# Last two channel norms by chunk pairs with centred values left in PSUM, and expert weights of image 1 picked during image 0

## The diff under test

- `channel_norm` now works in 7 units of one chunk of w=0 and the same chunk of w=1 (2 x 448 columns), and one unit of the class columns. TensorE applies the centring matrix, and the centred values stay in PSUM (three pairs of banks); ScalarE squares them from there and VectorE multiplies them from there, in four quarters of 64 partitions x 448. The subtraction on VectorE is gone. The variance is made by four products of 64 rows to 64 columns, into one pair of banks.
- In cn1 VectorE sums each unit over its columns right after writing it; the router adds these partial sums, and its two long sums are gone. It gets a table load on ScalarE.
- `router` picks W1 for w=0 alone, `experts` picks W2 for w=0 ahead of its first down product; the 16 W1 and 32 W2 picks of w=1 are put behind the evictions of steps 0 to 3.
- `experts` reads the up products' input in place (GpSimd's copy is gone). All loops of these stages are unrolled.
- cn2 adds the residual and stores by units (448 KB a store in place of 224 KB).

The diff, cut to its core (most removed lines, which stand in the kernel above, are left out):

```diff
-def channel_norm(nc, name, src, con, finish, product=None, after_product=None, on_pool=None, out_dma=None, setup=None):
+def channel_norm(nc, name, src, con, finish, out_dma=None):
     with ExitStack() as ctx:
         sb = lambda nm, shape, dt=F32: ctx.enter_context(nc.sbuf_tensor(f"{name}_{nm}", shape, dt))
         pb = lambda nm, shape, dt=F32: ctx.enter_context(nc.psum_tensor(f"{name}_{nm}", shape, dt))
         sem = lambda nm: ctx.enter_context(nc.semaphore(f"{name}_{nm}"))
...
+        UNITS = TIME // CH + 1
+        square = [sb(f"square{i}", [P, 2, CH]) for i in range(2)]
+        lnv, rstd = ([sb(f"{nm}{i}", [P, 2, CH]) for i in range(2)] for nm in ("lnv", "rstd"))
         eps = sb("eps", [P, 1])
...
+        ps_c = [pb(f"ps_c{i}", [P, 2, 512]) for i in range(3)]
+        ps_var = pb("ps_var", [P, 2, 512])
+        eps_set, cen_ps, square_ready, var_ps, ln_ready, rstd_ready, done, inner = (sem(n) for n in (
+            "eps_set", "cen_ps", "square_ready", "var_ps", "ln_ready", "rstd_ready", "done", "inner"))
+        stored = [sem(f"stored{i}") for i in range(2)]
+        half = [slice(C * p, C * p + C) for p in range(2)]
         with nc.Block() as block:
             @block.tensor
             def _(pe):
...
+                def centre(k):
+                    wait(pe, done, k - 2)
+                    for f in range(2):
+                        last = nc.tensor.matmul(ps_c[k % 3][:, f, 0:width(k)], con("centre"), pair(src, k)[:, f, :], start=True, stop=True)
+                    last.then_inc(cen_ps, 1)
+                def variance(k):
+                    pe.wait_ge(square_ready, k + 1)
+                    wait(pe, ln_ready, k)
+                    for q in range(2):
+                        for p in range(2):
+                            last = nc.tensor.matmul(ps_var[half[q], p, 0:width(k)], con("mean_ones")[half[p], half[p]], square[k % 2][half[p], q, 0:width(k)], start=True, stop=True)
+                    last.then_inc(var_ps, 1)
+                centre(0)
+                for k in range(UNITS):
+                    if k + 1 < UNITS:
+                        centre(k + 1)
+                    variance(k)
             @block.scalar
             def _(act):
...
+                load_ln_exp(nc)
                 act.wait_ge(eps_set, 1)
...
+                def squares(k):
+                    act.wait_ge(cen_ps, k + 1)
+                    wait(act, var_ps, k - 1)
+                    nc.scalar.activation(square[k % 2][:, :, 0:width(k)], ps_c[k % 3][:, :, 0:width(k)], ACT.Square).then_inc(square_ready, 1)
+                squares(0)
+                for k in range(UNITS):
+                    if k + 1 < UNITS:
+                        squares(k + 1)
+                    act.wait_ge(var_ps, k + 1)
+                    wait(act, rstd_ready, k - 1)
+                    nc.scalar.activation(lnv[k % 2][:, :, 0:width(k)], ps_var[:, :, 0:width(k)], ACT.Ln, bias=eps[:]).then_inc(ln_ready, 1)
+                    act.wait_ge(ln_ready, k + 1)
+                    wait(act, done, k - 1)
+                    nc.scalar.activation(rstd[k % 2][:, :, 0:width(k)], lnv[k % 2][:, :, 0:width(k)], ACT.Exp, scale=-0.5).then_inc(rstd_ready, 1)
             @block.vector
             def _(dve):
                 nc.vector.memset(eps[:], EPS).then_inc(eps_set, 1)
...
+                for k in range(UNITS):
+                    dve.wait_ge(rstd_ready, k + 1)
+                    quarters = [(half[p], q, half[q], ps_c[k % 3][half[p], q, 0:width(k)], rstd[k % 2][half[q], p, 0:width(k)]) for p in range(2) for q in range(2)]
+                    finish(dve, k, quarters, done, inner, stored)
             if out_dma is not None:
                 @block.sync
                 def _(sp):
...
+                    for k in range(UNITS):
                         sp.wait_ge(done, k + 1)
...
+                        out_dma(sp, k).then_inc(stored[k % 2], 16)
+                    for i in range(2):
+                        sp.wait_ge(stored[i], 16 * ((UNITS + 1 - i) // 2))
+def width(k):
+    return CH if k < TIME // CH else 1
+def pair(t, k):
+    if k < TIME // CH:
+        return t[:, 0:CLS].rearrange("p (f t) -> p f t", f=2)[:, :, k * CH:(k + 1) * CH]
+    return t[:, CLS:COLS].rearrange("p (f t) -> p f t", f=2)
...
-def router(nc, X3, scratch, tw, ew1, w1_sel, b1_sel, b2_mix, spread):
+def router(nc, partial, tw, ew1, hot, w1_sel, b1_sel, b2_mix, spread):
...
+                load_ln_exp(nc)
+                act.wait_ge(made, 6)
...
-                link(nc.vector.reduce_sum(sums[:, 0:1], X3[:, 0:TIME], AX.X))
-                dve.wait_ge(summed, 1)
-                link(nc.vector.tensor_tensor(sums[:], sums[:], X3[:, CLS:COLS], ALU.add))
+                link(nc.vector.reduce_sum(sums[:], partial[:], AX.X))
...
                 sums_at = count[0]
                 for e in range(E):
-                    for i, (w, c) in enumerate(((0, 0), (0, 1), (1, 0), (1, 1))):
...
+                    for c in range(2):
+                        dst, own = w1_sel[:, c * FF:(c + 1) * FF], ew1[:, e * FF:(e + 1) * FF]
                         if e == 0:
...
+                            ins = nc.vector.tensor_scalar(dst, own, hot[:, 0, c, 0:1], None, ALU.mult)
                         else:
...
+                            dve.wait_ge(made, sums_at + 2 * (e - 1) + c + 1)
+                            ins = nc.vector.scalar_tensor_tensor(dst, own, hot[:, 0, c, e:e + 1], dst, ALU.mult, ALU.add)
                         ins.then_inc(made, 1)
...
+                count[0] += 2 * E
...
-def experts(nc, X3, Y, ew2, w1_sel, w2_sel, b1_sel, b2_mix, spread):
+def experts(nc, X3, Y, ew1, ew2, hot, w1_sel, w2_sel, b1_sel, b2_mix, spread):
...
+        up_picked, down_picked = sem("up_picked"), [sem(f"down_picked{w}") for w in range(2)]
+        PER = TIME // CH
+        STEPS = [(w, w * TIME + i * CH, CH) for w in range(2) for i in range(PER)] + [(w, CLS + w, 1) for w in range(2)]
...
         with nc.Block() as block:
...
-                    nc.gpsimd.tensor_copy(xin[p][:, 0:n], X3[:, ds(at, n)]).then_inc(x_in, 1)
...
             @block.tensor
             def _(pe):
...
+                def up(k):
+                    w, at, n = STEPS[k]
+                    if k == PER:
+                        pe.wait_ge(up_picked, 2 * N_EXP)
                     for c in range(2):
                         for g in range(2):
                             j, r = 2 * c + g, slice(C * g, C * g + C)
...
+                            wait(pe, h_ready, 4 * (k - 1) + j + 1)
+                            nc.tensor.matmul(ps_h[j][:, 0:n], w1_sel[r, (2 * w + c) * FF:(2 * w + c + 1) * FF], X3[r, at:at + n],
                                              start=True, stop=True).then_inc(h_ps, 1)
...
-                        pe.wait_ge(w2_ready, 8 * N_EXP)
+                def down(k):
+                    w, at, n = STEPS[k]
+                    if k % PER == 0 and k < 2 * PER:
+                        pe.wait_ge(down_picked[w], 4 * N_EXP)
                     wait(pe, y_ready, k - 1)
                     for c in range(2):
                         for g in range(2):
                             j, i = 2 * c + g, 4 * g + 2 * w + c
                             pe.wait_ge(h_ready, 4 * k + j + 1)
...
+                            last = nc.tensor.matmul(ps_y[k % 2][C * g:C * g + C, 0:n], w2_sel[:, i * C:(i + 1) * C], hid[k % 2][j][:, 0:n],
                                                     start=(c == 0), stop=(c == 1), skip_group_check=True)
                     last.then_inc(y_ps, 1)
...
+                up(0)
+                for k in range(len(STEPS)):
+                    if k + 1 < len(STEPS):
+                        up(k + 1)
+                    down(k)
             @block.scalar
             def _(act):
...
+                for k, (w, at, n) in enumerate(STEPS):
                     wait(act, y_ps, k - 1)
                     for j in range(4):
                         c, g = j // 2, j % 2
                         act.wait_ge(h_ps, 4 * k + j + 1)
                         i = 4 * g + 2 * w + c
...
+                        nc.scalar.activation(hid[k % 2][j][:, 0:n], ps_h[j][:, 0:n], ACT.Gelu, bias=b1_sel[:, i:i + 1]).then_inc(h_ready, 1)
             @block.vector
             def _(dve):
+                def pick_down(w, e):
+                    for x, (g, c) in enumerate(((0, 0), (0, 1), (1, 0), (1, 1))):
+                        i = 4 * g + 2 * w + c
+                        dst, own, factor = w2_sel[:, i * C:(i + 1) * C], ew2[:, e * C:(e + 1) * C], spread[:, g, 1, w, c, e:e + 1]
+                        if e == 0:
+                            ins = nc.vector.tensor_scalar(dst, own, factor, None, ALU.mult)
+                        else:
+                            dve.wait_ge(down_picked[w], 4 * (e - 1) + x + 1)
+                            ins = nc.vector.scalar_tensor_tensor(dst, own, factor, dst, ALU.mult, ALU.add)
+                        ins.then_inc(down_picked[w], 1)
```

(135 more changed lines are left out.)

55 lines of the change are left out of this document (3 added, 52 removed).

## The program it belongs to

```python
h = concat([cls_tok, h], axis=1)                      # (4, 3137, 64)
h = h + mixer(_layernorm(h))
h = h + ffn(_layernorm(h))

def ffn(x, Wr, br, W1, b1, W2, b2, gamma, beta):      # B=4, S=3137, D=64, E=8, F=128
    logits = jnp.mean(x, axis=1) @ Wr + br            # one routing per image
    routing_weights = jax.nn.softmax(logits, axis=-1)
    ...
    top_w, top_i = jax.lax.top_k(rw_tok, 2)
    top_w = jax.nn.softmax(top_w, axis=-1)
    h = jax.nn.gelu(jnp.einsum('nd,edf->enf', xf, W1) + b1[:, None, :], approximate=False)
    y = jnp.einsum('enf,efd->end', h, W2) + b2[:, None, :]
    out = jnp.einsum('ne,end->nd', w_dense, y).reshape(B, S, D)   # w_dense: top_w at top_i
    return _layer_norm(out + x, gamma, beta)
```

## Baseline

| | |
|---|---|
| time, median of 3 runs | 1021.59 us (1020.02 to 1023.92) |
| profiled execution | 1023.87 us, span 1022.3 us |
| cn1, by the timeline | 874.1 to 902.3 us |
| router | 902.6 to 925.8 us |
| experts | 926.3 to 987.7 us |
| cn2 | 988.0 to the end |
| granted TensorE clock, 911 to 927 / 927 to 940 / 940 to 986 | 0.50 / 0.76 / 0.96 of full speed |

### One profiled run, no edit

The page is one execution under the profiler, slowest core; times in us unless marked ns, Lnnn a source line. Parts: engine busy times, 40 slices in busy tenths (PEclk is TensorE's granted clock), DMA queues, the critical chain, the costliest instruction groups (busy, mean ns, idle before and its releaser), DMA issues. The chain is left out here.

```text
span 1022.3 us, 32093 instructions
## 1 busy us (share of the span) xinstructions
PE 878.8 (86%) x13070; PEld 520.2 (51%) x13070; DVE 591.3 (58%) x1146; ACT 700.7 (69%) x1453; POOL 497.8 (49%) x559
## 2 busy tenths in 40 slices
PE   4988999999999889799999999996996687734996
PEld 1246766666667633377666666674332243311332
DVE  1335766666667511366666666673125899577238
ACT  2557688888887666578888888866655565742667
POOL 0306777677767400377677667771812467100100
PEclk9999999999999989699999999998999998866999
DMA  2000000000000000000000000000000000000003
GB/s 70 24 1 3 3 3 4 3 4 3 3 4 3 3 1 1 1 3 4 3 3 3 4 3 3 3 4 29 24 1 0 0 1 1 0 1 0 1 10 117
DMA packets 3681, 8.91 MB, mean 9 GB/s; under 512 B 550, under 2 KB 2764, under 8 KB 3540
## 3 DMA queue, kind: packets, MB, share of 16 engines
q1 hardware_dynamic: 3540, 6.90, 1.9%
HBM read 3.69 MB, written 3.21 MB: 7 GB/s over the span
## 5 line engine op out<-in xcount | busy, mean ns | idle before, releaser
L719 POOL TENSOR_TENSOR at_prob<-at_prob,at_mx 98x784 f32<-98x784 f32 x128 | 192.2, 1502 | 151.4 <-DVE at_mx L648 151.4
L643 DVE TENSOR_TENSOR at_prob<-at_ps_s,table 98x784 f32<-98x784 f32 x128 | 124.8, 975 | 149.5 <-PE at_ps_s L429 149.5
L560 ACT ACTIVATE at_probT<-at_ps_t 98x784 f32<-98x784 f32 x128 | 104.9, 820 | 80.6 <-PE at_ps_t L460 80.6
L648 DVE TENSOR_REDUCE at_mx<-at_prob 98x16 f32<-98x784 f32 x128 | 124.2, 970 | 4.4
L460 PE MATMUL at_ps_t<-common,at_prob 98*98 98x98 f32 x1024 | 114.0, 255 | 14.2 <-ACT at_prob L555 14.2
L429 PE MATMUL at_ps_s<-k_bd,q_bd 64*98 64x196 f32 x1024 | 119.8, 353 | 3.5 <-POOL k_bd L707 2.9
L555 ACT ACTIVATE at_prob<-at_prob 98x784 f32<-98x784 f32 x128 | 109.8, 858 | 8.8 <-POOL at_prob L719 7.1
L707 POOL TENSOR_TENSOR k_bd<-at_k_sb,common 128x392 f32<-128x392 f32 x128 | 109.0, 852 | 0.0
L460 PEld LDWEIGHTS at_ps_t<-common,at_prob 98*98 98x98 f32 x1024 | 88.1, 128 | 23.4 <-ACT at_prob L555 17.8
L429 PEld LDWEIGHTS at_ps_s<-k_bd,q_bd 64*98 64x98 f32 x1024 | 76.8, 165 | 36.6 <-issue 26.6
L583 ACT ACTIVATE at_rstd<-at_lnv 64x196 f32<-64x196 f32 x256 | 92.7, 362 | 2.4
(11 more groups left out here) (206 smaller groups left out, 1553.2 us busy)
## 6 DMA issues: line engine op xcount, KB each, us to landing
out<-res SPq DMA_DIRECT2D x14, 224.0 KB, 2.0
block_w<-in_blocks SPq DMA_DIRECT2D x2, 453.5 KB, 15.3
pat<-in_patches SPq DMA_DIRECT2D x8, 104.1 KB
ew<-in_ew SPq DMA_DIRECT2D x1, 512.0 KB, 4.1
tail_w<-in_tail_w SPq DMA_DIRECT2D x1, 475.5 KB, 3.3
table<-in_biases SPq DMA_DIRECT2D x2, 150.1 KB
ew<-in_ew SPq DMA_DIRECT2D x1, 256.0 KB, 4.3
common<-in_common SPq DMA_DIRECT2D x1, 236.0 KB, 10.3
```

What stands on the lines that cost most here:

```text
L560: nc.scalar.activation(probT[s % 2][:].rearrange("p (h x) q -> p h (x q)", h=2), ps_t[0:PAIR, :, 0:4 * PAIR], ACT.Copy).then_inc(t_ready, 1)
L643: nc.vector.tensor_tensor(prob[s % 2][:], ps_s[0:PAIR, :, SCORES].rearrange("p h (f x) -> p h f x", f=2), own, ALU.add).then_inc(biased, 1)
L648: nc.vector.reduce_max(mx[s % 2][:], prob[s % 2][:].rearrange("p h f (j k) -> p (h f j) k", k=TOK), AX.X).then_inc(max_ready, 1)
L719: nc.gpsimd.tensor_tensor(scored, scored, mx[s % 2][:].unsqueeze(2).to_broadcast([PAIR, 2 * NH, TOK]), ALU.subtract).then_inc(shifted, 1)
```

## Forecast, written ahead of the run

Each late stage's own chain was taken to count, VectorE's in the router and at the expert start. Picks -11, norms and sums together +3, unrolled steps -1 took 1021.6 to 1012.6 us; predicted 1012.5, range 1008.5 to 1017.5.

## Measured

About level: a run takes 0.21% more time than it did.

The changed kernel took 1024.71 us (median of 20 runs, 1020.68 to 1026.99) against 1021.75 us of the kernel before on the same chips: a ratio of 1.0021 (95% interval 1.0012 to 1.0031), so 0.2% slower. The four stages at the end, by the windows view (window, length, then busy us and number of instructions by engine, granted TensorE clock, DMA share, GB/s), in the order first norm, router, experts, last norm.

A forecast was written before the change was run, and what follows sets the result against it.

The forecast's parts named there:

- The 6 us that the prediction did count: Both norms: 4 us for the doubled first unit and cn1's class unit, 2 us lost in cn2, mostly first unit and stores.
- Half the picks leave the path: Router and expert start: half the W1 and W2 picks move behind evictions of steps 0 to 3, saving 11.0 us without stall.
- The 1 us hoped for from unrolled steps: Expert stage: unrolled steps without GpSimd's copy may return 1 us.
- A unit costs VectorE 3.3 us in the first norm and 3.6 in the last: Norms: four operations plus a 1.0 us sum in cn1; four scalings of 0.6 us plus a 1.1 us addition in cn2.
- The units follow one another at VectorE's pace: Both norms: VectorE's work, 3.3 and 3.6 us a unit, was taken as the unit's time; no wait between units was counted.
- The sums save 3 us in the router: Router: the 3.4 us long sum leaves, about 3 us saved, but seven sums come back in the first norm.
- The strongest way to the other side: Norms: serial quarter variance products cost TensorE 4.6 us a unit instead of 3.4, time about 1029 us; no chance given.

## Afterwards

### Why the prediction was wrong

The prediction was 1012.5 us, 0.9% faster; measured were 1024.71 us, 0.2% slower. Router and expert stage gave 16.7 us, where 15 had been counted (11 for the picks, 3 for the sums, 1 for unrolled steps). The two norms became 19.0 us longer (28.5 to 37.1 and 34.3 to 44.7 us), where 6 had been counted, and that took it all back. The main cause: the packed variances force VectorE to multiply a unit in four operations of 64 partitions, which cost as much as operations of 128 (0.62 us each in the first norm), so that dropping the subtraction saved VectorE nothing; and these operations lie in a loop through TensorE and ScalarE in which VectorE waits another 7.1 us. With the variances laid out straight, in two products of all 128 rows, and the centring buffer released earlier in the last norm, the norms took 30.7 and 33.3 us and the kernel 1004.71 us, ratio 0.9838 (0.9808 to 0.9869). In the first norm, where the early release has no part, laying them straight alone took 6.3 us off.

The 6 us that the prediction did count, for starting with twice the work and for the ends, came about as sized, as far as the starts go: VectorE's first multiplication stands 8.6 us behind the start of the first norm in place of 6.3, and 8.0 in place of 4.8 in the last, 5.5 us of the 19.0. The other 13.5 us lie behind it, where the prediction had counted next to nothing.

Point by point:

- *Half the picks leave the path, 11.0 us.* Right, and too small. With the split of the picks and the new expert stage alone the kernel took 1008.09 us, ratio 0.9865 (0.9843 to 0.9887), and by its stages 3.7 us less in the router and 9.2 in the expert stage. The picks of image 1 in steps 0 to 3 stalled nothing, as foreseen. Most of the 2 us on top came from TensorE: before, its first down products took 3.26 us behind the wait of 7.7 us for the picks, at a granted clock of 0.50; now 0.7 us of wait stand ahead of them, and they take 1.72 us at a clock of 1.00. The 1 us hoped for from unrolled steps does not show: from one step's down products to the next it is 3.36 us in both kernels.
- *A unit costs VectorE 3.3 us in the first norm and 3.6 in the last.* This step failed first, by its size. It priced four operations at a spacing of 0.54 us that was read between a subtraction and a multiplication (and its addends, 2.2 + 1.0 and 4 x 0.6 + 1.1, give 3.2 and 3.5). The quarters start 0.63 us apart in the first norm (2.53 us for four) and 0.70 in the last (2.78 us): 3.68 and 4.0 us a unit. Over seven units each that is 2.7 + 2.8 = 5.5 us. The count itself should have warned: of the two subtractions and two multiplications of a pair of chunks the change drops the first two and cuts the other two in four, so nothing was saved there at all.
- *The units follow one another at VectorE's pace.* This step failed second, and more. A unit's variance stands on TensorE's queue behind the next unit's centring, and its Ln on ScalarE's queue behind the next unit's square; the square needs that centring, and the centring waits for VectorE to be done with the unit two before. Nothing in the prediction followed that wait. VectorE's gaps, 1.7 us in the first norm and 5.4 in the last (33.4 us from the first scaling to the class unit, less seven units of 4.0; 4.4 of the 5.4 are the two waits of 2.2 us), make 7.1 us. With the buffer released after the scalings in place of after the residual addition, the kernel took 1019.85 us, ratio 0.9986 (0.9970 to 1.0002) against 1.0021; with the variance put ahead of the next centring and Ln and Exp ahead of the next square, 1019.47 us, ratio 0.9983 (0.9969 to 0.9997). The two terms add up to 12.6 us, nearly all of the 13 by which the norms were undercounted.
- *The sums save 3 us in the router.* Right in the router (7.5 us less, of which the picks account for 3.7), but the seven sums are no saving: with the two long sums put back the kernel took 1024.80 us, ratio 1.0025, the same. VectorE's time in the first norm fell by 7.8 us, and the norm by 2.2, since the loop held two units to 7.35 us and VectorE's freed time turned into gaps of up to 3.8 us.
- *The strongest way to the other side was the quarter products running one after another.* It did not come about: four quarter products took 0.98 us. The Trainium skill, "TensorEngine Tiling (Array Packing)", section "64×64 Mode (4 tiles)", lists such quarters as tiles of their own, and the trace agrees. The loss came behind them. The Trainium skill says on the same page, section "PSUM Bottleneck": "Tiling speeds up TensorE but not PSUM evacuation". The trace agrees as to the variance itself, which ScalarE's Ln reads out of PSUM in 1.00 us packed and 1.01 us straight. What became dearer is VectorE's multiplication, since the packed roots lie on other partitions than half of the values: 2.53 us in place of the 1.09 us of one operation of 128 x 896.
- *TensorE's clock was left out.* The granted clock of the last norm fell from 0.95 to 0.74, and the centring behind a wait of 3.5 us took 3.17 us in place of 1.77. The loop hands that on to VectorE. In the first norm VectorE's only gap between units, 1.7 us, stands behind a centring of 3.07 us; behind one of 1.77 us, after as long a wait, there is none. With the waits of the last norm filled by products whose results nobody reads, the centring took 1.71 us, and the gap behind the first filled wait was 0.83 us in place of 2.23. So by the traces the low clock is about 1.4 us of a gap of 2.2. No time shows it: the kernel with the filled waits took 1021.78 us, ratio 1.0006 (0.9989 to 1.0022), not told apart from the changed kernel's, and in another wait the filling products held the centring back by 1.3 us themselves. How much of the 19.0 us the clock accounts for stays open. With the order of the work changed, the clock of the last norm was 0.81, below the 0.95 of before, and the gaps of 2.2 us were gone all the same.

The regular gap of 2.2 us on VectorE was the sign to look for in the trace. The Trainium skill, "Perfetto Trace Analysis", section "Optimization Strategy", says that a gap which repeats on the engine that should be saturated can mean too few buffers for the next tile. The trace agrees in part: TensorE waits for a PSUM buffer. But another order of the work on TensorE and ScalarE, without any further buffer, was enough to close the gap.

### What to carry to other kernels

Price a VectorE operation by its columns, not by its partitions (64 and 128 partitions cost the same here): a layout on TensorE that leaves the result split over partition halves is paid back by whoever reads it. Where an engine takes the next unit's first product ahead of this unit's second, follow the wait of the first, since everything behind it in the queue inherits it. And when a stage is made of dependent hand-overs, freed time on one engine comes back as a gap until the loop that sets the pace is found.

### What the runs showed of the hardware

- VectorE: 64 x 448 in f32 took 0.622 us, 128 x 448 0.625 us, 128 x 896 1.09 us, all a multiplication, with one operand in PSUM in the first and third.
- TensorE: four products of 64 rows to 64 columns and 448 wide took 0.98 us together, two of 128 to 128 1.67 to 1.77 us. After an idle stretch of 3.49 us, at a granted clock of 0.54, the same two took 3.17 us; after stretches of 2.3 us 2.86 us in one place and 1.77 us in another.
